# Another order of the second head's work in an eight-core attention and feed-forward kernel

### What is the reference?

```python
h = einsum('bct,bcd->bdt', x, cond_weights[condition])   # 128 x 32 x 512
qkv = h @ w_qkv.T            # 32 query heads, 8 key/value heads, head size 128
scores = q k^T / sqrt(128)   # causal, 32 tokens, 4 query heads for each key head
x = x + (softmax(scores) @ v) @ w_dense.T
h = x @ W.T + 0.5 * (x @ lora_A[label]) @ lora_B.T
x = x + h @ (scale * (qweight - zero_point)).T + bias
```

### Which lines change?

In the second stage (i = 1) TensorE issued three queries, the attention of head 0, the fourth query, one dense product, the scores, the bound for head 2, three dense products and the values. It now issues all four queries, the attention of head 0, the values, the scores, one dense product, the bound for head 2 and the other three dense products. The queue of VectorE takes one weight maximum directly after the first scores, one after the first low probabilities and one after the attention's evictions, evicts the values before the second softmax, and does the update of the first dense product behind the first part of that softmax. ScalarE evicts the values before the second exponential. The amount of work is the same, and the stages from i = 2 on are not touched.

```diff
@@ ScalarE
             probabilities_high(0)
+            split(1)
+            projected(1, QT + 2)
+            split(1)
+            projected(1, QT + 3)
+            attended(0)
+            split(1)
+            projected(1, VT)
+            exponentials(1)
+            split(3)
+            probabilities_high(1)
+            split(3)
-            STEPS = {1: (1, 1, 0, 0, 1, 3, 3), KV - 1: (1, 1, 1, 1, 2, 3, 3)}
-            for i in range(1, KV):
+            STEPS = {KV - 1: (1, 1, 1, 1, 2, 3, 3)}
+            for i in range(2, KV):
...
@@ VectorE
             scales("d0")
+            dense_undo(0)
             scores(0)
+            next_max(1)
             projected(1, QT)
             probabilities(0)
             projected(1, QT + 1)
             probabilities_low(0)
-            MAXIMA = {1: (0, 1, 0, 2, 1, 1), 2: (1, 1, 1, 1, 1, 1), KV - 3: (1, 1, 1, 0, 1, 2), KV - 2: (1, 1, 1, 1, 1, 1),
+            next_max(1)
+            projected(1, QT + 2)
+            projected(1, QT + 3)
+            attended(0)
+            next_max(1)
+            score_undo(1)
+            projected(1, VT)
+            scores(1)
+            update(0, 0)
+            scales(2)
+            score_undo(2)
+            update(0, 1)
+            probabilities(1)
+            update(0, 2)
+            probabilities_low(1)
+            next_max(1)
+            update(0, 3)
+            next_max(1)
+            MAXIMA = {2: (1, 1, 1, 1, 1, 1), KV - 3: (1, 1, 1, 0, 1, 2), KV - 2: (1, 1, 1, 1, 1, 1),
...
-            for i in range(1, KV):
+            for i in range(2, KV):
...
@@ TensorE
                 project(i, QT)
                 if i == 1:
-                    project(i, QT + 1)
-                    project(i, QT + 2)
+                    for t in range(QT + 1, QT + G):
+                        project(i, t)
                 attend(i - 1)
+                if i == 1:
+                    values(i)
+                    scores(i)
+                    dense(i - 1, 0)
+                    bound(i + 1)
+                    for c in range(1, NC):
+                        dense(i - 1, c)
+                    continue
                 if i > 1:
```

More of the change, by code:

```diff
@@ L443, in _ @@
                     projected(i, QT)
-                if i == 1:
-                    split(steps[0])
-                    projected(i, QT + 2)
                 attended(i - 1)
@@ L703, in _ @@
                 attended(i - 1)
-                if i == 1:
-                    next_max(maxima[1])
                 if i > 1:
@@ L724, in _ @@
                     event(i + 1)
-                if i == 1:
-                    dense_undo(0)
                 next_max(maxima[3])
                 update(i - 1, 0)
-                if i == 1:
-                    score_undo(1)
                 scores(i)
```

### What does the profiler show before the change?

How to read it: one execution, slowest core, us unless ns; L and a number is a source line. 1 busy time by engine, 2 the same in 40 slices (tenths; PEclk the granted TensorE clock), 3 DMA queues, 4 the chain that set the end, 5 groups by cost and what they waited for, 6 DMA issues and landing times.

```text
span 285.4 us, 5512 instructions; the slowest of 8 cores (281.9 to 285.4 us)
## 1 busy us (share of the span) xinstructions
PE 266.2 (93%) x2287; PEld 147.9 (52%) x2287; DVE 211.8 (74%) x371; ACT 156.8 (55%) x204; POOL 102.0 (36%) x63
## 2 busy tenths in 40 slices
PE   4488998989999999999999999999999999999994
PEld 1476453436444654464446445644464644445782
DVE  0687877998779787878787779788979775653464
ACT  2056576628663766467655765575468699612010
POOL 4011450507150805080517052605171487107200
PEclk9999999999999999999999999999999999999999
DMA  5798543232422332242224221002740000000004
GB/s 131 242 350 312 214 141 97 76 120 77 147 76 74 91 134 74 77 134 88 75 76 153 70 90 59 0 2 74 261 147 2 0 2 0 2 0 2 0 0 147
DMA packets 8808, 27.24 MB, mean 95 GB/s; under 512 B 1488, under 2 KB 1872, under 8 KB 8656
## 3 DMA queue, kind: packets, MB, share of 16 engines
q1 hardware_dynamic: 8064, 26.30, 27.6%
q10 hardware_dynamic: 720, 0.59, 0.7%
HBM read 25.84 MB, written 1.05 MB: 94 GB/s over the span
## 4 chain that ended last, share of the span: by engine, by line
PE 71%; DVE 15%; ACT 6%; DMA 3%; issue 2%; POOL 1%; DVEq 0%; SPq 0%; ACTq 0%
PE pP L864 25%; PE pD L927 23%; PE pP L851 6%; PE pP L887 5%; DMA XN<-x_rows 3%; ACT RQ L379 2%; DVE BM L492 2%; PE pA L987 2%; ACT WQ L377 2%; PE pS L915 2%; DVE QHL L498 2%; DVE AHL L561 2%; PE pS L899 1%; PE pA L812 1%; PE pS L987 1%
## 5 line engine op out<-in xcount | busy, mean ns | idle before, releaser
L864 PE MATMUL pP<-CHL,WQ 128*128 128x512 f16 x468 | 105.0, 379 | 1.6 <-DVE WQ L498 1.0
L927 PE MATMUL pD<-AHL,WD 128*128 128x512 f16 x384 | 85.7, 379 | 1.3 <-issue 0.6
L330 POOL TENSOR_TENSOR WQ<-RQ,WQ 128x1024 f16<-128x1024 f32 (+1 forms) x27 | 56.4, 2099 | 64.0 <-ACT RQ L379 64.0
L864 PEld LDWEIGHTS pP<-CHL,WQ 128*128 128x128 f16 x468 | 44.6, 99 | 52.6 <-DVE WQ L498 1.1
L927 PEld LDWEIGHTS pD<-AHL,WD 128*128 128x128 f16 x384 | 36.9, 99 | 44.6 <-issue 2.5
L330 POOL TENSOR_TENSOR WD<-RD,WD 128x1024 f16<-128x1024 f32 x16 | 34.0, 2130 | 68.5 <-ACT RD L379 68.5
L377 ACT ACTIVATE WQ<-RQ,SC 128x1024 f16<-128x1024 f32 (+1 forms) x27 | 30.3, 1124 | 8.9 <-DVE SC L522 8.9
L492 DVE TENSOR_REDUCE BM<-RQ 128x1 f32<-128x1024 f32 (+1 forms) x29 | 34.3, 1194 | 0.3
L498 DVE SCALAR_TENSOR_TENSOR QHL<-pP,QHL 128x512 f16<-128x512 f32 x32 | 22.0, 689 | 15.0 <-ACT QHL L394 14.7
L568 DVE SCALAR_TENSOR_TENSOR X<-pD,undo,X 128x512 f32<-128x512 f32 x32 | 23.6, 737 | 10.1 <-PE pD L927 10.1
L379 ACT ACTIVATE RQ<-RQ,SC 128x1024 f32<-128x1024 f32 (+1 forms) x27 | 30.2, 1120 | 0.0
(11 more groups left out here) (124 smaller groups left out, 293.9 us busy)
## 6 DMA issues: line engine op xcount, KB each, us to landing
RQ<-w_heads SPq DMA_DIRECT2D x24, 512.0 KB, 4.4
RD<-w_dense SPq DMA_DIRECT2D x16, 512.0 KB, 3.3
X<-x_cols SPq DMA_DIRECT2D x1, 1024.0 KB, 18.5
RQ<-w_base SPq DMA_DIRECT2D x2, 512.0 KB, 6.2
RQ<-q_ffn SPq DMA_DIRECT2D x2, 512.0 KB, 4.1
out<-XN SPq DMA_DIRECT2D x3, 256.0 KB, 2.9
XN<-x_rows ACTq DMA_DIRECT2D x2, 256.0 KB, 9.2
XN<-x_rows SPq DMA_DIRECT2D x2, 256.0 KB, 9.0
```

The lines of the kernel that those rows point to most:

```text
L330: pool.tensor_tensor(part(pair, 1), raw(pair), part(pair, 0), ALU.subtract).then_inc(s["w_lo"], 1)
L864: last = mm(pP[number(i, t) % 2][:, :], head_piece(i, t, w, c), CHL[:, h, c, :], start=(c == 0 and w + h == 0), stop=(c == NC - 1 and w == 1))
L927: last = mm(pD[c % 2][:, :], WD[i % 2][:, w, c, g * P:(g + 1) * P], AHL[:, h, g, :], start=(g == 0 and w + h == 0), stop=(g == G - 1 and w ...
```

### How long did it take before?

| | |
|---|---|
| time, median of 3 | 287.4 us (287.22 to 288.99) |
| profiled execution | 287.13 us, span 285.4 us |
| TensorE matmul | 266.2 us busy (93%) |
| VectorE | 211.8 us (74%) |
| ScalarE | 156.8 us (55%) |
| GpSimd | 102.0 us (36%) |
| spans of the eight cores | 281.9 to 285.4 us |
| chain that ended last | PE 71%, DVE 15%, ACT 6%, DMA 3% |

### Did it help?

Run time went down by 0.97%.

The changed kernel took 285.02 us in the median (lowest 284.37) against 287.46 us before: a ratio of 0.9903, 95% interval 0.9875 to 0.9931, or 2.8 us less (2.0 to 3.6). Timed again, the ratio was 0.9912 (0.9881 to 0.9943), 2.5 us less. The forecast was 285.8 us, 1.6 us less, with a range from 284.8 to 287.2 us. The median with the change lies just inside it, but the ratio puts the changed kernel at 284.7 us.

A forecast was written before the change was run, and what follows sets the result against it. TensorE bounds the later stages, so only 2.83 us of second-stage waits can be won: less 0.2, 0.4 and 0.3 that is 1.9 us, 1.5 by replay, 1.6 taken. Forecast 285.8 us, 8 times in 10 within 284.8 to 287.2.

The forecast's parts named there:

- TensorE as the bound behind the second stage: Stages after the change: TensorE busy 15.96 of 16.00 us from 80 to 96 us, so only second-stage gaps can be won.
- the 0.89 us wait for the probabilities: First attention, waiting on the low half of the probabilities: the fourth query fills it, leaving about 0.2 us for a bank.
- the wait for the evictions (0.61 us): First dense product, waiting on the first attention's four evictions: the values product (2.84 us) covers them, so it goes.
- that for the third maximum (0.69 us): Scale bound, waiting on the third maximum of weights: the maxima are done ahead, so the 0.69 us goes.
- The wait ahead of the dense product that needs a freed bank: Last dense product waited 0.64 us on VectorE's X2 update; now the third waits some 0.4 us, the update behind the softmax.
- The wait for the bound of the dense weights: Third stage, waiting on the fifth maximum, only about 1.5 us sooner: the 0.47 us wait grows to about 0.8 us.
- four gaps of 2.83 us: Second-stage TensorE waits of 0.89, 0.61, 0.69 and 0.64 us; less 0.2, 0.4 and 0.3 they give 1.9 us.
- a replay by the rows' durations: Queues replayed with the durations in the trace: gain 1.5 us, against 1.9 by the gaps; 1.6 us taken.
- the third stage's keys: Key product of the third stage on TensorE: starts about 1.7 us earlier.
- the five waits: TensorE waits around the second stage: the four of 0.89, 0.61, 0.69, 0.64 us, and 0.47 us for the dense weights' bound.
- The way to a slower kernel: VectorE: early maxima and values delay update and next head's scales; GpSimd delivers third-stage keys some 3 us late, 288.8 us.
- the subtraction ahead of the second exponential: VectorE, feeding the second exponential: at 61.45 us before, expected at about 60.4 us.

### Why the direction was right and the size wrong

**Where the gain could be.** The prediction took TensorE as the bound behind the second stage, and the gain as waits of TensorE inside it, passed on to the end. That held. The four stages behind the third lasted 28.04 us before and after, the engine was busy 15.96 of 16.00 us from 80 to 96 us in both, and the time from the start of the first scores to that of the third, called the interval here, fell from 47.97 to 45.65 us, within 0.05 us of it on each of the eight cores.

**The main cause of the measured gain** is that TensorE waits less for VectorE, by two things together: weight maxima stand in and ahead of the places where VectorE waited, and the values product and the scores run while the four evictions of the first attention are made. In the old order of TensorE the earlier maxima alone gave 46.93 us, 1.04 us of the gain. With the values and the scores put ahead of the first dense product as well, and the fourth query still behind the attention, it was 45.07 us, another 1.86. The fourth query ahead of the attention took back 0.58 us, which leaves the measured 2.32. Both things are needed when the four queries stand ahead of the attention: with the three maxima as one block behind the evictions the interval was 47.90 to 47.96 us on the cores at full clock, no gain, as the third dense product then waited 2.05 us. With the values put back to the end the first dense product waited 3.31 us and the interval was 50.1 us or more, some 47.9 us by an estimate without the lower clock behind that wait and again some 15 us later (50.13 less 1.69 and 0.56). The values ahead without the early maxima, in the old order of attention and fourth query, was not run.

**The fourth query.** The prediction had it moved ahead of the attention to fill the 0.89 us wait for the probabilities with 0.2 us left, and counted the difference as gain. The wait did go that way (0.20 us was left), but it wasn't worth 0.69 us. With the attention put back ahead of the fourth query and the rest of the change kept, the interval was 45.07 us, 0.58 less. The later attention starts its evictions, the softmax and the update later, and TensorE pays for it ahead of the third dense product (0.46 us) and of the bound of the dense weights (0.53 us), two waits that aren't there with the attention ahead. The prediction listed each wait and its remainder, but did not see that the two remainders were caused by the part that removed the first.

**The waits that were to go.** The prediction had the wait for the evictions (0.61 us) and that for the third maximum (0.69 us) vanish; both did. The wait ahead of the dense product that needs a freed bank was to shrink from 0.64 to about 0.4 us; 0.46 was measured. The prediction said that the update which frees that bank stood behind a whole softmax before; in the trace it stands behind its first part only (the first softmax row at 59.23, the update at 63.16, the sum behind it at 63.83 us). The wait for the bound of the dense weights was to grow from 0.47 to about 0.8 us, and was 0.53.

**The step that failed** is the size of the sum: four gaps of 2.83 us less what would be left of them gave 1.9 us, a replay by the rows' durations 1.5, and 1.6 was taken; 2.32 us was measured in the interval. Three things made it too small, by some 0.2, 0.2 and 0.3 us.

First, the mis-sized term is the growth of the wait for the bound of the dense weights, put at 0.3 us and measured as 0.06. The maximum it waits for was to start 1.5 us sooner and the third stage's keys 1.7 us; counted from the first scores they started 2.31 us (29.74 against 32.05) and 2.37 us sooner (27.81 against 30.18). Before, that maximum stood behind the eviction of the values, which waited 1.12 us for ScalarE; after, the values are evicted long ahead and no wait is left in VectorE's chain down to it. With this wait counted, the idle times in the rows fell from 3.30 to 1.19 us, 2.11 less where the forecast sum was 1.9.

Second, a wait costs more than the idle time in its row: a product of twelve matmuls has 2.75 us in its row but takes 2.60 us from start to start (55.35 to 57.95 us after the change; 5.17 us for two, 61.30 to 66.47). The first dense product before started 3.38 us behind the fourth query (50.22 to 53.60), 0.78 us over the 2.60, where the row said 0.61. Counted so, the five waits were 3.99 us before (1.04, 0.78, 0.75, 0.79, 0.63) and 1.64 after (0.35, 0.61, 0.68), 2.35 less, which is the measured gain but for 0.03.

Third, the replay's 1.5 was trusted over the 1.9. Why the replay came out lower is not shown; that it took the rows' durations for the blocks is a likely part of it.

The Trainium skill (Perfetto Trace Analysis, Per-engine timelines) says that the end of a TensorE instruction is estimated from its size and not observed; the 2.75 us row against 2.60 us from start to start agrees. The Trainium skill (TensorE: Matmul & The Clock Gate, Wait — 56ns, not 53.3ns?) puts consecutive matmuls of 512 columns 215.7 ns apart at 2.4 GHz; the trace agrees with 5.17 us for 24, 215 ns each.

**The rest of the measured difference.** The medians differ by 2.4 us and the ratio means 2.8 us, beside 2.32 us in the interval. In the two profiled executions 0.44 us of 2.8 was an earlier start of the first scores, ahead of anything that changed, and that start ranges from 35.5 to 39.1 us over the cores before and from 35.6 to 38.7 us after. The repeat of the change gave 0.9912 (0.9881 to 0.9943). So the start-up's spread is large enough for the rest, which was not shown further; a gain of a few tenths elsewhere isn't excluded.

**The way to a slower kernel** was that early maxima push the update and the scales later on VectorE. They didn't: the first maximum went where VectorE had rested 1.27 us, and the subtraction ahead of the second exponential came 1.2 us earlier from the first scores (21.19 us, 59.85 less 38.66, against 22.35, 61.45 less 39.10). The mechanism is real where the maxima stand as one block behind the evictions: there the third dense product waited 2.05 us for the update instead of 0.46.

### What carries over to other kernels?

Where several in-order queues feed one busy engine, price a reordering by which queue sets the end of the stage: filling a wait of the busy engine by moving work ahead of a producer also delays everything that hangs on that producer. Put long independent work into the places where the feeding engine rests, and put a product that needs nothing new behind one whose results need several evictions. For a replay, take matmul blocks from start to start, not the durations of their rows, and take a wait as the excess of the start over that.

### What did the runs show of the hardware?

TensorE's granted clock can fall behind an idle stretch of 2 us, and whether it does differs from core to core with the same program. With the three early maxima as one block behind the evictions of the first attention, all eight cores waited some 2.05 us ahead of the third dense product. On six of them the time from the first scores to the third was 47.9 us, on two 48.8 us. The busy times of the engines on a core of the six, and on one of the two, in stretches that start some 2 us behind that wait (length, then TensorE, its weight load, VectorE, ScalarE and GpSimd with counts, then the granted clock and the DMA):

```profile
64.00:66.00 2.00, 2.00 (x11) 0.91 (x10) 1.90 (x5) 1.63 (x2) 1.33 (x1) 1.00 0.00 0
```

```profile
66.00:68.00 2.00, 2.00 (x6) 0.76 (x5) 1.90 (x4) 1.74 (x2) 1.23 (x1) 0.50 0.00 0
```

The granted clock stayed at 1.00 on the first and went to 0.50, the lower level of 1.2 GHz, on the second. There the two dense products took 6.86 us from start to start in place of 5.18, 1.68 us more; 0.9 us of it reached the third scores, as the bound of the dense weights, which waited 0.53 us on the six cores, didn't have to wait. The timeline of TensorE on the second core:

```profile
64.10 7.03 PE L945 MATMUL pD<-AHL,WD 128*128 128x512 f16 x24 [2.06 <-issue]
70.96 1.24 PE L882 MATMUL pP<-CHL,WQ 128*128 128x512 f16 x5
```

The Trainium skill (TensorE: Matmul & The Clock Gate, What's actually happening) has the clock gated by how busy TensorE has been, with the two levels of 1.2 and 2.4 GHz; the 0.50 and 1.00 of these rows agree with the two levels. With the values late the wait was 3.31 us, and behind it the first dense product took 1.3 to 2.5 us longer to the next start than the 2.68 us of the kernel before, on all eight cores. In the kernels before and after, where no wait in this stretch is longer than 0.9 us, the granted clock was 1.00 on all eight cores from 38 to 84 us.
